# A LoRA gather moved later, a fourth raw weight slot, and a strip's quarter chunks loaded singly

**Profile.** One profiled execution on the slowest core, in us unless ns is written; L12 is line 12 of the kernel. 1 busy time (PEld: TensorE's weight loads), 2 busy tenths in 40 slices (PEclk: granted clock), 3 DMA queues, 4 the chain that ended last, 5 costly groups with the idle time before them and its releaser, 6 DMA issues. The chain is left out here.

```text
span 215.6 us, 3771 instructions; the slowest of 8 cores (211.8 to 215.6 us)
## 1 busy us (share of the span) xinstructions
PE 202.2 (94%) x1512; PEld 193.1 (90%) x1512; DVE 150.0 (70%) x181; ACT 102.4 (47%) x165; POOL 24.6 (11%) x33
## 2 busy tenths in 40 slices
PE   7999996099999999989998999999999999999994
PEld 5789996099998999979997999999999999999994
DVE  1448343987967997986889797885976967956102
ACT  2458326447544596727536364462452542632110
POOL 4013300042100000300104003003002002000000
PEclk9999999559999999999999999999999999999999
DMA  3995999653995000958349058193292391100102
GB/s 81 279 311 146 297 199 347 185 186 99 293 298 213 24 27 24 262 200 277 139 96 336 34 173 292 21 315 132 44 329 94 75 343 67 53 3 24 49 3 73
DMA packets 16465, 34.73 MB, mean 161 GB/s; under 512 B 1952, under 2 KB 10144, under 8 KB 16384
## 3 DMA queue, kind: packets, MB, share of 16 engines
q1 hardware_dynamic: 16240, 33.58, 49.5%
q0 software_dynamic: 208, 0.92, 1.7%
HBM read 30.29 MB, written 4.19 MB: 160 GB/s over the span
## 5 line engine op out<-in xcount | busy, mean ns | idle before, releaser
L993 PE MATMUL bank<-xa,w_ops 128*128 128x272 f32 (+1 forms) x152 | 45.5, 299 | 1.0 <-ACT bank L548 1.0
L997 PE MATMUL bank<-xa,w_ops 128*128 128x272 f32 (+1 forms) x152 | 44.6, 294 | 0.0
L995 PE MATMUL bank<-xa,w_ops 128*128 128x272 f32 (+1 forms) x152 | 44.6, 293 | 0.0
L993 PE MATMUL bank<-xs,w_ops 128*128 128x272 f32 (+1 forms) x112 | 32.5, 290 | 0.6 <-DVE xs L681 0.6
L997 PE MATMUL bank<-xs,w_ops 128*128 128x272 f32 (+1 forms) x112 | 32.0, 286 | 0.0
L995 PE MATMUL bank<-xs,w_ops 128*128 128x272 f32 (+1 forms) x112 | 32.0, 286 | 0.0
L993 PEld LDWEIGHTS bank<-xa,w_ops 128*128 128x128 f32 x152 | 29.7, 196 | 2.2 <-DVE w_ops L681 1.2
L995 PEld LDWEIGHTS bank<-xa,w_ops 128*128 128x128 f32 x152 | 29.9, 197 | 0.0
L997 PEld LDWEIGHTS bank<-xa,w_ops 128*128 128x128 f32 x152 | 29.6, 195 | 0.0
L681 DVE TENSOR_TENSOR w_ops<-w_raw,w_ops 128x1024 fp32r<-128x1024 f32 x18 | 21.9, 1222 | 9.7 <-ACT w_ops L430 8.5
L987 POOL TENSOR_TENSOR quads<-quads,ident 128x128 f32<-128x128 f32 x16 | 13.4, 844 | 115.7 <-DMA quads<-w_t 115.7
(11 more groups left out here) (125 smaller groups left out, 450.7 us busy)
## 6 DMA issues: line engine op xcount, KB each, us to landing
quads<-w_t SPq DMA_DIRECT2D x32, 512.0 KB, 7.3
w_raw<-w_t SPq DMA_DIRECT2D x15, 512.0 KB, 6.9
x_raw<-x_t SPq DMA_DIRECT2D x16, 256.0 KB, 8.0
out_t<-stage SPq DMA_DIRECT2D x32, 128.0 KB, 6.5
first_raw<-w_t SPq DMA_DIRECT2D x1, 512.0 KB, 5.4
ids<-ids_in SPq DMA_DIRECT2D x1, 4.5 KB, 1.9
adp<-ba_in,rows POOLq DMA_INDIRECT x1, 6.6
adp<-a_in,rows POOLq DMA_INDIRECT x1, 9.0
```

The source lines that it names most:

```text
L993: nc.tensor.matmul(bank_[:, at_], op[:, 0, k], x_op[:, k, 0, at_], start=fresh and k == 0, stop=False, skip_group_check=not fresh)
L995: nc.tensor.matmul(bank_[:, at_], op[:, 0, k], x_op[:, k, 1, at_], start=False, stop=False, skip_group_check=not fresh)
L997: return nc.tensor.matmul(bank_[:, at_], op[:, 1, k], x_op[:, k, 0, at_], start=False, stop=stop and k == KQ - 1, skip_group_check=not fresh)
```

**Old kernel.**

- time, median of 3 runs: 217.62 us (217.43 to 218.5)
- time of the profiled execution: 217.38 us
- its span, slowest core (of 211.8 to 215.6): 215.6 us
- TensorE busy: 202.2 us, 94%
- VectorE busy: 150.0 us, 70%
- ScalarE busy: 102.4 us, 47%
- GpSimd busy: 24.6 us, 11%
- HBM traffic over the span: 160 GB/s

**Reference program.**

```python
x = x + einsum('bnr,bor->bno', einsum('bni,bri->bnr', x, B0[id0]), A0[id0])
base  = einsum('bsi,oi->bso', x, weight) + bias
low   = einsum('bsi,bri->bsr', x, a1[id1])
delta = einsum('bsr,bor->bso', low, b1[id1])
x = x + base + scale[id1] * delta
```

**Patch.**

- The gather of adapter 1's up rows is issued behind weight 8's diagonal instead of behind weight 3's; `round_up1` stands behind `round_a22(1)`, `rest_up1` behind `rest_w(11)`.
- A fourth raw slot lies in the unused end of `xs4`, the operand S4's place, so that a chunk waits for the one four before it. The first two late operands, in the same place, wait for weight 12.
- The third strip's quarter chunks are issued one by one, each when the operand read from it is done.
- The second half's cross term stands behind early product 11, its `z1` passes behind weight 14.
- In the second strip, ScalarE's `seed_u3` and VectorE's `sum_g` stand ahead of the next strip's B22 operand; `rest_s(S4, 1)` stands ahead of `sum_t(1, 0)`.

```diff
-RAW = 3
+RAW = 4
...
+        raw_s4 = at("raw_s4", xs4_at + 4 * 3 * KQ * P, [P, KQ, P])
...
+        raws = [w_raw[:, i] for i in range(RAW - 1)] + [raw_s4]
+
+        def early_raw(j):
+            return raws[ring(j)]
+
         def early_slot(j):
-            return w_ops[:, ring(j)]
+            return w_ops[:, (j - 1) % OPS]
...
-                sp.dma_start(w_raw[:, ring(j)], w_t[early_chunk(j)]).then_inc(raw_landed[ring(j)], 16)
+                sp.dma_start(early_raw(j)[:], w_t[early_chunk(j)]).then_inc(raw_landed[ring(j)], 16)
...
+
+            def load_quads_2():
+
+                for i, n in ((1, T3), (3, T4), (0, T1), (2, B22)):
+                    sp.wait_ge(t_ready, late_nth(0, n) + 1)
+                    load_quad(2, i)
...
             load_quads(1)
-            for i in range(STAGE, STRIPS - 1):
-                store_c11(i)
-            load_quads(2)
+            store_c11(STAGE)
+            store_c11(STAGE + 1)
+            load_quads_2()
+            store_c11(STAGE + 2)
             store_c11(STRIPS - 1)
...
+
+                    act.wait_ge(w_ready, 12)
                     for half in range(2):
...
             round_w(5)
-            round_up1()
             save_p1(2)
...
             round_a22(1)
+            round_up1()
             round_w(11)
             round_s(S2, 0)
...
             round_w(13)
-            round_z1(1)
             act.wait_ge(bias_landed, 16)
             round_g(1)
             stage_c11(0)
             seed_p1(4)
             round_w(14)
             round_g(2)
+            round_z1(1)
             stage_c11(1)
...
                 save_p5(s)
+                if s == 1:
+                    seed_u3(s)
                 if more:
                     round_t(s + 1, B22)
-                seed_u3(s)
+                if s > 1:
+                    seed_u3(s)
                 if more:
                     round_t(s + 1, T3)
...
                     if 0 < s < 3:
-                        dve.wait_ge(w_ready, len(EARLY) - 1)
+
+                        dve.wait_ge(w_ready, 12 + (2, 1)[s - 1])
...
             rest_a12(3)
             rest_w(5)
-            rest_up1()
             rest_w(6)
...
             rest_w(11)
+            rest_up1()
             rest_s(S2, 0)
...
             rest_w(13)
-            rest_z1(1)
             rest_g(1)
             sum_t(0, 0)
             copy_g(3)
             sum_t(0, 1)
             rest_w(14)
             rest_g(2)
+            rest_z1(1)
             sum_s(S1, 0)
...
             rest_g(6)
             copy_g(7)
+            rest_s(S4, 1)
             sum_t(1, 0)
-            rest_s(S4, 1)
             rest_t(0, B22)
...
                     sum_t(s + 1, 2)
+                if s == 1:
+                    sum_g(s)
+                if more:
                     rest_t(s + 1, B22)
-                sum_g(s)
+                if s > 1:
+                    sum_g(s)
                 if more:
                     rest_t(s + 1, T3)
                     sum_t(s + 1, 3)
...
-                if j == RAW:
+                if j == STRIPS:
                     pool.wait_ge(rows_up1_ready, 1)
-                    pool.wait_ge(w_ready, 2)
                     pool.indirect_dma_start(up_raw[HALF:P], None, up_in,
                                             bass.IndirectOffsetOnAxis(ap=rows_up1[:, 1:2], axis=0)
                                             ).then_inc(up1_landed, 16)
@@ -1136,12 +1158,12 @@
...
             early(10)
-            cross_term(1)
             turn_g(1)
             pe.wait_ge(z1_ready[0], 1)
             pe.wait_ge(up1_ready, 1)
             rank_c11(0)
             early(11)
+            cross_term(1)
             turn_g(2)
             rank_c11(1)
             early(12)
```

More of the change, by code:

```diff
@@ L92, in two_adapter_layers @@
         w_ops, _ = sb("w_ops", [P, OPS, 2, KQ, P], F32R)
-        w_raw, _ = sb("w_raw", [P, RAW, KQ, P])
+        w_raw, _ = sb("w_raw", [P, RAW - 1, KQ, P])
         up, _ = sb("up", [P, DIM], F32R)
@@ L429, in round_w @@
                     act.wait_ge(product_done, j - OPS + 1)
-                nc.scalar.copy(early_slot(j)[:, 0], w_raw[:, ring(j)]).then_inc(w_rounded, 1)
+                nc.scalar.copy(early_slot(j)[:, 0], early_raw(j)[:]).then_inc(w_rounded, 1)
             def round_A0(half):
@@ L704, in rest_w @@
                 dve.wait_ge(w_rounded, j)
-                rest(early_slot(j)[:, 1], w_raw[:, ring(j)], early_slot(j)[:, 0], w_ready)
+                rest(early_slot(j)[:, 1], early_raw(j)[:], early_slot(j)[:, 0], w_ready)
             def rest_A0(half):
@@ L973, in _ @@
                     s = EARLY[j][1]
-                    at_ = w_raw[:, ring(j), 2 * s % KQ]
+                    at_ = early_raw(j)[:, 2 * s % KQ]
                     raw_wait(pool, j)
                     nc.gpsimd.tensor_tensor(at_, at_, ident[:], ALU.add).then_inc(diagonal_added, 1)
-                if j == RAW:
+                if j == STRIPS:
                     pool.wait_ge(rows_up1_ready, 1)
-                    pool.wait_ge(w_ready, 2)
                     pool.indirect_dma_start(up_raw[HALF:P], None, up_in,
```

**Predicted.** The prediction took TensorE to bound the kernel. Gains of at most 7.1 + 2.6 + 1.0 = 10.7 us, less 1.7 for the later gather, led to 208.6 us, between 206.4 and 212.4.

**After the run.** New time over old: 0.9671, so faster.

The changed kernel takes 210.81 us (median of 4 runs, 210.22 to 211.35) against 217.97 us (4 runs, 217.43 to 218.5): ratio 0.9671, 95% interval 0.9628 to 0.9713, or 7.2 us less.

What follows compares the result with a forecast made beforehand.

Steps and rivals of the forecast that it cites:

- The first stop: Ahead of the turn behind early product 5: TensorE's 7.1 us wait for the gt copy mostly goes, copy near 36 us.
- The half clock: In the 11 us after TensorE's 7.1 us wait: granted clock 0.75 goes back to full, worth 2.6 us.
- The fourth slot: At weights 6 and 7: transfers start one weight sooner, helping both be rounded during the fifth weight's matmuls; no size given.
- The late gather: Issued at weight 8's landing, it lands near 49 us and delays the first rank matmul one to three us; 1.7 taken off.
- The second strip's microsecond: Late in the second strip: the wait for the bank copy goes through singly loaded quarter chunks and an earlier seed, 1.0 us.
- the 1.0: The gain in us expected from removing the bank copy wait late in the second strip.
- the price of 1.7: The us taken off the gain because adapter 1's later gather and passes would delay the first rank matmul.
- the two large terms: TensorE's wait for the gt copy, 7.1 us, and the lowered clock in the 11 us after it, 2.6 us.

**Why the prediction was right, and where it missed.**

**Main cause.** Two parts together make the gain of 7.2 us: the order of ScalarE's and VectorE's lists, and the fourth raw slot. A weight here is a chunk of 512 KB that lands in a raw slot, is rounded by ScalarE and completed by VectorE (its rest). In the kernel before, both engines stood in order behind a gather of adapter 1's up rows that their next weights did not need, and TensorE stopped for up to 7.1 us. With adapter 1's two passes moved alone the kernel took 0.991 of the time before. With the fourth slot and all else of the change, but adapter 1 in its old place, it took 1.0025. With the whole change but for the gather, issued early as before, it took 0.970; with everything 0.967. Clearing the order brings the engines to the weights, and then the weights must be there. The kernel before with the passes and the slot and nothing else was not run. Of the rest of the change, the third strip's part could be put back with the time at 0.966; the moved cross term and operand S4's rest were in the kernel that took 1.0025, so by themselves they bring nothing, but what they do beside the other parts was not measured.

**The first stop.** Behind early product 5 TensorE turns a small matrix of the rank side, and for that it waited for VectorE's copy into gt, 4.4 to 7.1 us on the eight cores, longest on the slowest. The prediction had this wait go, with the copy near 36 us. It came at 32.7 to 34.5 us on the eight cores, and no core waits there any more. That the order was the reason was right: with adapter 1's gather and passes alone put back, the stop is 4.0 to 9.3 us again. The Trainium skill, page "TensorE: Matmul & The Clock Gate", section "Architectural detail: the array is 16× 32×32, not 1× 128×128", says that ScalarE and VectorE take their queues strictly first in, first out. The trace agrees: on the slowest core before, weight 6's rounding started at 36.42 us, without a wait of its own, behind the scaled copy that the gather had held to 33.98 and one short bank copy:

```profile
36.42 1.04 ACT L430 CAST w_ops<-w_raw 128x1024 fp32r<-128x1024 f32 x1
```

**The half clock.** The prediction had the half clock behind that stop go too, for 2.6 us, from the matmuls missing between 43 and 54 us (granted clock 0.75). Matmul by matmul it was 2.3: early product 6, of 24 matmuls, took 5.4 us before, nearly all of it at the half level, and takes 3.1 now. Its first and last matmul, before and after:

```profile
43.31 0.60 PE L993 MATMUL bank<-xa,w_ops 128*128 128x272 f32 x1
48.60 0.29 PE L997 MATMUL bank<-xa,w_ops 128*128 128x272 f32 x1
...
34.79 0.39 PE L1015 MATMUL bank<-xa,w_ops 128*128 128x272 f32 x1
37.78 0.29 PE L1019 MATMUL bank<-xa,w_ops 128*128 128x272 f32 x1
```

This step held at its place; but on the profiled slowest core about 1.5 us came back behind a new stop at the next turn (granted clock 0.72 from 52 to 58 us): twelve of 16 rank-side matmuls started 0.21 us apart instead of 0.12, and four of the next product 0.23 instead of 0.125.

**The fourth slot.** The prediction gave the slot a helping part, to have weights 6 and 7 ready for the first stop, and no price. This was mis-sized and misplaced: without the slot the changed kernel keeps only 3.3 of the 7.2 us (ratio 0.985), yet its first stop stays away (at most 0.3 us); weight 10 lands at 46.1 us instead of 42.7 in the median of the cores, and a later turn waits for it, at longest 1.0 to 4.3 us. With the slot, the fifth chunk's transfer waits for no rest, and a hole in the stream closes. From 13 to 20 us the transfers of the eight cores run at 219 to 262 GB/s before and at 307 to 340 after; 90 GB/s more for 7 us is 0.6 MB, about one chunk of 512 KB. The runs tie this to the slot: 227 to 257 GB/s in the changed kernel without it, 308 to 343 with it and adapter 1 in its old place. The slowest core's line before and after, busy time by engine (granted clock, DMA share and GB/s last):

```profile
13.00:20.00 7.00, 6.54 (x51) 6.10 (x50) 5.00 (x9) 5.95 (x10) 1.93 (x3) 1.00 0.62 219
```

```profile
13.00:20.00 7.00, 6.41 (x49) 5.97 (x48) 4.42 (x8) 4.58 (x8) 2.32 (x3) 1.00 0.98 311
```

**The late gather.** The prediction took off 1.7 us because the gather, now issued behind weight 8, would land near 49 us and delay the first rank matmul. This step failed in its mechanism. The gather landed at 46.9 us on the slowest core (34.5 plus 12.4), its last pass ended at 55.3, and the first rank matmul ran at 58.9 behind work that left TensorE no gap: it delayed nothing there. What came instead was a stop one turn earlier, behind weight 10, of 2.0, 0.8 and 1.1 us on three cores, with the half clock on one. With the gather alone put back behind weight 3, weight 10 landed no sooner in the median (42.8 us against 42.7), but between 42.3 and 44.0 instead of 40.1 and 45.6, and weight 8 landed 2.7 us later, while the turn of the first stop waited up to 2.8. In stretches of 5 to 7 us from 13 to 40 us the DMA engines' share is 0.80 to 1.03 with the gather late and 0.91 to 1.07 with it early, so its place decides mainly which chunk pays; the time was 0.970 against 0.967. The Trainium skill, page "DMA: Bandwidth & Descriptors", section "Issuing engines are not separate DMA queues", says of DMAs that the gpsimd and sync engines start that they run on the same 16 DMA engines and interleave. The trace agrees with the 2.7 us by which weight 8 lands later behind the early gather.

**The second strip's microsecond.** The prediction had a wait of 1.0 us for ScalarE's bank copy, late in the second strip, go with quarter chunks loaded singly and an earlier seed. This step failed. The wait did shrink to 0.3 us or less, but on every core 0.5 to 0.8 us of waiting for VectorE's rest stood at the next rank matmul. With this part alone put back, the 1.0 us returned, that other wait was gone, and the time was 0.966 of the time before against 0.967, a difference well inside the noise. The whole stretch between the first and the last rank matmul, which holds it, became longer: 146.1 to 146.3 us before, 146.4 to 147.9 after, here on the slowest core of each (first and last start behind the durations):

```profile
L1008 PE MATMUL bank<-zr,up x32: 279/283/387, 66.5 to 212.6; 128*128 128x256 f32 x32
```

```profile
L1030 PE MATMUL bank<-zr,up x32: 279/283/388, 58.9 to 206.4; 128*128 128x256 f32 x32
```

On these two cores it is 1.4 us longer. From one matmul's start to the next, 0.6 of it is the second cross term, which now stands inside this stretch (0.3 us), with the wait for VectorE at the adapter turn behind it (0.2 us here, 0.2 to 0.6 on five of the cores); 0.3 is what the second strip's trade cost here, 0.9 more ahead of the rank matmul against 0.7 less at the bank copy; for the last half microsecond no run shows a cause.

**The sum.** From core 3, the slowest in the profile before, to core 5, the slowest after: 7.1 of the stop, 2.3 of the clock, 0.3 of the moved cross term, and 1.2 because core 5 ends early product 5 that much sooner than core 3 did; against it 2.0 of the new stop, 1.5 of its clock and 1.4 of the longer stretch. That is 6.0; the spans differ by 215.6 - 209.4 = 6.2. The forecast of 208.6 us was 2.2 too low, and 2.8 on this pair: the 1.0 never came, and the price of 1.7 stood for a delay that did not happen, where a new stop and its clock cost 3.5 on the profiled slowest core. In the three other executions the slowest core ended as late (208.4 to 209.6 us) at a clock of 0.999 or 1.000; what held it there was not traced. That the total still fell inside the forecast range, 206.4 to 212.4 us, is owed to the two large terms, and in part to luck: 1.2 of the cores' difference and 1.4 of the longer stretch, in no term of the forecast, nearly cancel.

**What to carry to other kernels.**

A wait for data that isn't needed yet costs what stands behind it in the same engine's list; move it behind the work that has its data, and ask at once which transfer that work waits for next. A buffer that lets one more load start pays only where the engines would reach that load, so try the two together before either is thrown out. A wait that goes is worth nothing until the next wait on the same chain is read: here the seed's microsecond turned into a rank matmul's wait.

**What was not expected of the hardware.**

Here a stop of TensorE did not set the clock behind it by its length alone. In the changed kernel with three raw slots instead of four, core 4 stopped 3.5 us ahead of the second turn and kept the full level, core 6 stopped 1.7 us there and, from 1.2 us behind the stop, ran at the half level for about 3 us (matmul starts 0.21 us apart instead of 0.12). Busy time of both, core 4 first (granted clock third from the end):

```profile
46.00:52.00 6.00, 4.51 (x37) 4.29 (x35) 2.36 (x2) 3.40 (x4) 1.50 (x3) 1.00 0.83 281
52.00:58.00 6.00, 4.03 (x32) 3.86 (x33) 5.42 (x5) 2.25 (x3) 0.75 (x1) 1.00 0.76 266
...
46.00:52.00 6.00, 4.26 (x33) 3.87 (x32) 5.08 (x5) 5.18 (x5) 1.87 (x3) 1.00 0.73 258
52.00:58.00 6.00, 6.00 (x39) 6.00 (x38) 4.71 (x6) 3.02 (x5) 0.00 (x0) 0.72 0.73 253
```

So stops of 1.7 to 3.5 us cost here their length, or their length and about 1.5 us more (core 6 here; core 5 of the changed kernel after 2.0 us). Which core sets the time changes from execution to execution: in the four of the changed kernel it was core 5, 3, 5 and 0.
